# First projections with two groups in flight and the weight folding behind them; node entry by pairs of groups

## The edit

The folding loses its phase: its loads are issued behind those of x, its matrix products and scalings run in the projection phase after the eighth group, and its store ends that phase. x is loaded by groups. The projection of q and k writes two sets of banks in turn, that of v one bank, and ScalarE instead of VectorE takes v out; q and k heads are transposed 128 rows at a time rather than 64; the bias of the output projection is added by GpSimd. The loops are written out. A new function `enter_nodes` replaces `between` ahead of the feed-forward stages: VectorE works on statistics of 1024 tokens at a time, and norms two tiles of each four while ScalarE norms the other two. The first unit's node stays in SBUF (tile `xk`), and its weights `w1` are loaded in that phase, so the attention begins with no load of them.

```diff
-def fold_weights(nc, banks, wraw, scal, bias, wf_dram):
+def project_first(nc, banks, xres, ident, x_dram, wqkv, temp_rows, proj_b, qk_dram, v_dram, wraw, scal, bias, wf_dram):
...
+        qk_bank, v_bank, x_bank, turn_bank = ((1, 2), (7, 0)), 3, 4, (5, 6)
+        fold_bank, sum_bank = (4, 3, 1, 2, 7, 0), 4
...
+                def load_x(j):
+                    sp.dma_start(x_rows(j), x_dram.rearrange("(t p) d -> p t d", p=P)[:, 4 * j:4 * j + 4, :]
+                                 ).then_inc(x_loaded[j], 16)
+                load_x(0)
+                sp.dma_start(wt[:, :], wqkv).then_inc(w_loaded, 16)
+                load_x(1)
+                sp.dma_start(trow[:, :], temp_rows).then_inc(loaded, 16)
+                sp.dma_start(pb[:, :], proj_b).then_inc(loaded, 16)
+                for j in range(2, NG):
+                    load_x(j)
+                sp.dma_start(sc[:, :, :], scal).then_inc(raw_loaded, 16)
+                sp.dma_start(be[:, :, :], bias).then_inc(raw_loaded, 16)
                 for c in range(NODES):
+                    sp.dma_start(raw[:, c, :], wraw[c]).then_inc(raw_loaded, 16)
...
                 sp.wait_ge(cbias_out, 1)
+                sp.dma_start(wf_dram.rearrange("c p n -> p c n"), wf[:, :, :]).then_inc(wf_stored, 16)
...
                 def project(j):
                     pe.wait_ge(xT_copied, j + 1)
+                    wait(pe, qkn_ready, j - 1)
+                    wait(pe, v_out, j)
+                    for m in range(3):
+                        out = v_bank if m == 2 else qk_bank[j % 2][m]
+                        for t in range(4):
+                            mm = nc.tensor.matmul(banks[:, out, t * C:(t + 1) * C], xT[j % 2][:, t * P:(t + 1) * P],
                                                   wt[:, m * C:(m + 1) * C], start=True, stop=True)
                     mm.then_inc(qkv_done, 1)
+                def turn_heads(j):
+                    pe.wait_ge(qkn_ready, j + 1)
+                    wait(pe, heads_ready, j)
+                    for qk in range(2):
                         for t in range(4):
+                            mm = nc.tensor.transpose(banks[:, turn_bank[qk], t * P:(t + 1) * P], qkn[j % 2][:, t, qk, :],
+                                                     ident[:, :])
                     mm.then_inc(turned, 1)
...
+                pe.wait_ge(w_loaded, 16)
+                for j in range(NG):
+                    turn_x(j)
+                    if j > 1:
+                        turn_heads(j - 2)
+                    project(j)
+                turn_heads(NG - 2)
+                pe.wait_ge(raw_loaded, 16 * (NODES + 2))
+                pe.wait_ge(xT_copied, NG)
+                fold(0)
+                pe.wait_ge(v_out, NG)
+                fold(1)
+                fold(2)
+                fold(3)
+                turn_heads(NG - 1)
+                fold(4)
+                fold(5)
+                pe.wait_ge(vbias, NODES)
+                pe.wait_ge(prepared, NODES)
+                for c in range(NODES):
+                    nc.tensor.matmul(banks[:, sum_bank, 400 + c:401 + c], wf[:, c, WF_O:WF_O + P], bv[:, c:c + 1],
+                                     start=True, stop=True).then_inc(cbias, 1)
...
+                variance(0)
...
+                for j in range(NG):
+                    normalise(j)
+                    if j + 1 < NG:
+                        variance(j + 1)
+                    if j > 0:
+                        scale_heads(j - 1)
+                scale_heads(NG - 1)
+                dve.wait_ge(raw_loaded, 16 * (NODES + 2))
+                for c in range(NODES):
+                    fold(c)
+                dve.wait_ge(cbias, NODES)
+                dve.wait_ge(prepared, NODES)
+                nc.vector.tensor_tensor(wf[:, :, WF_CB], banks[:, sum_bank, 400:400 + NODES], bq[:, :], ALU.add
+                                        ).then_inc(cbias_out, 1)
...
+                def copy_turned(j):
+                    act.wait_ge(xT_done, j + 1)
+                    wait(act, qkv_done, j - 1)
+                    nc.scalar.activation(xT[j % 2][:, :], banks[:, x_bank, :], ACT.Copy).then_inc(xT_copied, 1)
...
+                def take_v(j):
+                    at = j % 2
+                    wait(act, v_stored[at], 32 * (j // 2))
+                    for hg in range(2):
+                        op = nc.scalar.activation(
+                            vt[at][:, hg, :, :, 0:D1],
+                            banks[:, v_bank, :].rearrange("p (t c) -> p t c", c=C)[:, :, 64 * hg:64 * hg + 64].rearrange(
+                                "p t (h d) -> p t h d", d=D1), ACT.Copy)
+                    op.then_inc(v_out, 1)
+                def take_heads(j):
+                    at = j % 2
+                    act.wait_ge(turned, j + 1)
+                    wait(act, stored[at], 64 * (j // 2))
+                    nc.scalar.activation(heads[at][:, 0, :], banks[:, turn_bank[0], :], ACT.Identity, scale=tscale[:, 0:1])
+                    nc.scalar.activation(heads[at][:, 1, :], banks[:, turn_bank[1], :], ACT.Copy).then_inc(heads_ready, 1)
+                ln.root(nc, act, 0)
+                act.wait_ge(temp, 1)
+                act.wait_ge(const, 4)
+                for j in range(NG):
+                    copy_turned(j)
+                    if j + 1 < NG:
+                        ln.root(nc, act, j + 1)
+                    if j > 0:
+                        norms(j - 1)
+                        take_v(j - 1)
+                    if j > 1:
+                        take_heads(j - 2)
+                norms(NG - 1)
+                take_v(NG - 1)
+                take_heads(NG - 2)
+                take_heads(NG - 1)
...
+                for j in range(NG):
+                    pool.wait_ge(x_normed, j + 1)
+                    nc.gpsimd.tensor_tensor(x_rows(j), x_rows(j), pb[:, None, :].to_broadcast([P, 4, C]), ALU.add
+                                            ).then_inc(biased, 1)
+                pool.wait_ge(raw_loaded, 16 * (NODES + 2))
+                for c in range(NODES):
+                    nc.gpsimd.tensor_scalar(wf[:, c, WF_Q:WF_Q + P], raw[:, c, 0:P], sc[:, c, 0:1], None, ALU.mult)
+                    nc.gpsimd.tensor_scalar(wf[:, c, WF_O:WF_O + P], raw[:, c, 6 * P:7 * P], sc[:, c, 3:4], None, ALU.mult)
+                    nc.gpsimd.tensor_scalar(bq[:, c:c + 1], be[:, c, 0:1], sc[:, c, 0:1], None, ALU.mult).then_inc(prepared, 1)
...
         @block.tensor
         def _(pe):
             if ffn:
-                pe.wait_ge(s.loaded, load_count)
                 pe_wide(b_banks(("k", 0)), (w1[:, WF_K:WF_K + P], xk)).then_inc(s.b_filled, 1)
-                pe_wide(b_banks(("qh", 0)), (w1[:, WF_QH:WF_QH + P], xq)).then_inc(s.b_filled, 1)
+                pe_wide(b_banks(("qh", 0)), (w1[:, WF_QH:WF_QH + P], xk)).then_inc(s.b_filled, 1)
                 pe.wait_ge(s.b_taken, rb.count_ahead(("k", 0)))
-                pe_turned(b_banks(("v", 0)), xv, w1[:, WF_V:WF_V + P]).then_inc(s.b_filled, 1)
+                pe_turned(b_banks(("v", 0)), xk, w1[:, WF_V:WF_V + P]).then_inc(s.b_filled, 1)
...
-            sp_load(sp, 0, 0, None)
+            if not ffn:
+                sp_load(sp, 0, 0, None)
...
+def enter_nodes(nc, banks, xres, ident, tag, nodes, wf_dram, w1, xk):
+    with ExitStack() as ctx:
+        ph = Phase(nc, ctx, tag)
+        NP = NG // 2
...
+        def tiles_of(q):
+            return slice(8 * q, 8 * q + 8)
+        def node_tile(q):
+            return xk if q == 0 else xT[q % 2]
+        with nc.Block() as block:
+            @block.sync
+            def _(sp):
+                sp.dma_start(w1[:, :], wf_dram[0][:, 0:W1_N]).then_inc(w_loaded, 16)
+                for q in range(NP):
+                    sp.wait_ge(copied, 2 * q + 2)
+                    sp.dma_start(nodes[q], node_tile(q)[:, :]).then_inc(stored[q % 2], 16)
+                for k in range(2):
+                    sp.wait_ge(stored[k], 16 * (NP // 2))
+                sp.wait_ge(w_loaded, 16)
+            @block.tensor
+            def _(pe):
+                for j in range(NG):
+                    pe.wait_ge(low, j + 1)
+                    pe.wait_ge(high, j + 1)
+                    wait(pe, copied, j - 3)
+                    for t in range(4):
+                        mm = nc.tensor.transpose(banks[:, j % 4, t * P:(t + 1) * P], xn[j % 4][:, t, :], ident[:, :])
+                    mm.then_inc(turned, 1)
+            @block.vector
+            def _(dve):
+                def variance(q):
+                    at = tiles_of(q)
...
+                    nc.vector.tensor_scalar(var_eps[:, at], mean_var[:, at, 1], 1e-5, None, ALU.add).then_inc(var_ready, 1)
+                def scales(q):
+                    at = tiles_of(q)
+                    dve.wait_ge(dev_ready, q + 1)
+                    nc.vector.reciprocal(rdev[:, at], dev[:, at]).then_inc(rdev_ready, 1)
+                    dve.wait_ge(rdev_ready, q + 1)
```

(189 more changed lines are left out.)

204 lines of the change are left out of this document (63 added, 141 removed).

## The computation

```python
x = x + attn_a(layernorm(x), qkv_w, temperature, proj_w, proj_b)   # x: 4 x 1024 x 128, 16 heads of 8, q and k scaled to unit length
x = x + ffn(layernorm(x), ...)                                     # the same weights both times
x = x + scan(layernorm(x), ...)                                    # selective state space scan
x = x + ffn(layernorm(x), ...)

# ffn: six nodes, each an attention over 1024 tokens, 8 heads of 16
nodes = {-1: inputs}
for c in range(6):
    q = ew[c, 0] * (nodes[in_q] @ We[eq] + be[eq])
    k = ew[c, 1] * (nodes[in_k] @ We[ek] + be[ek])
    v = ew[c, 2] * (nodes[in_v] @ We[ev] + be[ev])
    nodes[c] = act_w[c] * mha(q, k, v, Wq[c], Wk[c], Wv[c], Wo[c]) + q
return layernorm(nodes[5]) * ln_g + ln_b
```

## Where the time went without the edit

| what | value |
|---|---|
| time, median of 3 runs | 6106.34 us (6105.9 to 6107.55) |
| the profiled execution: its time, its span | 6105.6 us, 6103.6 us |
| TensorE's granted clock, mean of the span | 0.963 |
| busy share of the span: PE, DVE, ACT, POOL | 92%, 84%, 71%, 24% |
| row maxima on DVE in the feed-forward attention (line 896) | 6144 instructions, 3795.6 us |
| exponentials on ACT in the feed-forward attention (line 735) | 3072 instructions, 2977.1 us |

### Profiler output for the unedited kernel

The page is one execution under the profiler, slowest core; times in us unless marked ns, Lnnn a source line. Parts: engine busy times, 40 slices in busy tenths (PEclk is TensorE's granted clock), DMA queues, the critical chain, the costliest instruction groups (busy, mean ns, idle before and its releaser), DMA issues. The chain is left out here.

```text
span 6103.6 us, 105513 instructions
## 1 busy us (share of the span) xinstructions
PE 5638.2 (92%) x40004; PEld 1742.0 (29%) x40004; DVE 5129.5 (84%) x8768; ACT 4329.1 (71%) x5084; POOL 1444.1 (24%) x1659
## 2 busy tenths in 40 slices
PE   5799987999999999999996775999999999999996
PEld 4122222222222222222222332222222222222221
DVE  4899966888888888888875996888888888888885
ACT  2477774777777777777774554677777777777774
POOL 0122201212212212212204985212212212212211
PEclk8799997999999999999997997899999999999998
DMA  3222203222222122122112333222222122122121
GB/s 125 80 77 77 66 23 98 66 83 93 64 84 93 63 86 93 61 88 93 62 45 67 123 121 104 69 84 93 63 86 93 62 87 93 62 87 90 63 77 51
DMA packets 275289, 487.07 MB, mean 80 GB/s; under 512 B 82004, under 2 KB 103636, under 8 KB 273764
## 3 DMA queue, kind: packets, MB, share of 16 engines
q1 hardware_dynamic: 272868, 477.24, 24.6%
q10 hardware_dynamic: 1920, 3.15, 0.2%
HBM read 219.29 MB, written 48.91 MB: 44 GB/s over the span
## 5 line engine op out<-in xcount | busy, mean ns | idle before, releaser
L896 DVE TENSOR_REDUCE ffn_half_max<-banks 128x1 f32<-128x512 f32 x6144 | 3795.6, 679 | 545.4 <-PE banks L605 517.4
L735 ACT ACTIVATE ffn_probs<-banks 128x1024 f32<-128x1024 f32 x3072 | 2977.1, 1021 | 696.7 <-PE banks L622 675.1
L622 PE MATMUL banks<-ffn_q_stack,ffn_k_stack 64*128 64x512 bf16 (+1 forms) x12288 | 2434.8, 379 | 31.1 <-ACT ffn_probs L735 4.1
L605 PE MATMUL banks<-ffn_k_stack,ffn_q_stack 64*128 64x512 bf16 x6144 | 2154.8, 386 | 32.7 <-DMA ffn_q_stack<-ffn_q_parts 26.7
L634 PE MATMUL banks<-ffn_probs,ffn_v 128*32 128x512 f32 x12288 | 1635.6, 605 | 0.0
L622 PEld LDWEIGHTS banks<-ffn_q_stack,ffn_k_stack 64*128 64x128 bf16 (+1 forms) x12288 | 728.1, 94 | 1537.6 <-ACT ffn_probs L735 1044.3
L605 PEld LDWEIGHTS banks<-ffn_k_stack,ffn_q_stack 64*128 64x128 bf16 x6144 | 571.0, 94 | 900.7 <-DVE ffn_half_max L896 686.8
L867 POOL CAST ffn_max_parts<-ffn_negmax 128x16 bf16<-128x16 f32 x192 | 37.9, 198 | 2827.2 <-DVE ffn_negmax L901 2827.2
L896 DVE TENSOR_REDUCE first_half_max<-banks 128x1 f32<-128x512 f32 x1024 | 631.9, 679 | 43.9 <-PE banks L605 41.7
L735 ACT ACTIVATE first_probs<-banks 128x1024 f32<-128x1024 f32 x512 | 497.7, 1021 | 130.3 <-PE banks L622 127.9
L622 PE MATMUL banks<-first_q_stack,first_k_stack 64*128 64x512 bf16 (+1 forms) x2048 | 402.8, 380 | 10.0 <-ACT first_probs L735 3.6
(11 more groups left out here) (224 smaller groups left out, 3733.2 us busy)
## 6 DMA issues: line engine op xcount, KB each, us to landing
ffn_k_stack<-ffn_k_parts SPq DMA_DIRECT2D x576, 128.0 KB, 2.6
ffn_q_stack<-ffn_q_parts SPq DMA_DIRECT2D x560, 128.0 KB, 2.4
scan_c_dma<-scan_bc SPq DMA_DIRECT2D x64, 512.0 KB, 3.8
ffn_xk<-node_values SPq DMA_DIRECT2D x48, 512.0 KB, 4.6
ffn_xq<-node_values SPq DMA_DIRECT2D x48, 512.0 KB, 5.6
ffn_xv<-node_values SPq DMA_DIRECT2D x48, 512.0 KB, 7.2
ffn_oT<-ffn_ctx_sb SPq DMA_DIRECT2D x768, 32.0 KB, 2.0
ffn_xr<-node_values SPq DMA_DIRECT2D x48, 512.0 KB, 4.3
```

Source lines behind the costliest of these rows:

```text
L605: nc.tensor.matmul(a_bank(key), qs[pa][rows, 4 * b + pair, qb * P:(qb + 1) * P], ks[pa][rows, 4 * b + pair, half * HALF:(half + 1) * HALF] ...
L622: return nc.tensor.matmul(out[:, b, :], ks[p][rows, at, kb * P:(kb + 1) * P], qs[p][rows, at, (g % 2) * HALF:(g % 2 + 1) * HALF], start=ma ...
L735: nc.scalar.activation(probs[:, at:at + 2, :], b_banks(key), ACT.Exp).then_inc(s.b_taken, 1)
L896: nc.vector.tensor_reduce(half_max[:, g % 2, r % 2, (r % 8) // 2, b, r // 8:r // 8 + 1], a_bank(key), AX.X, ALU.max, negate=True).then_inc ...
```

## On the chip

Change in run time: -1.7%.

| what | before | after |
|---|---|---|
| time, median of 3 runs | 6106.34 us | 6004.84 us (6001.74 to 6007.54) |
| ratio of the times | | 0.9833, 95% interval 0.9811 to 0.9855 |
| span of the profiled execution | 6103.6 us | 5999.9 us |
| granted clock of TensorE, mean of the span | 0.963 | 0.966 |

A forecast was written before the change was run, and what follows sets the result against it. The change was taken to act in three short stretches that nothing overlaps, the start and two node entries. Savings of 54 us and twice 18.5 us (37 us) sum to 91 us, so 6015 us; range 5998 to 6036 us.

The forecast's parts named there:

- the cycle of a group: Projection phase before the first attention: 6.9 us from projection's start to norms' end, plus 0.8, 0.8 and 0.9: 9.4 us.
- The start: Stretch before the first attention: claimed to end near 106 us instead of 160, 54 us saved.
- The first projection: Projection phase before the first attention: its first projection was put at about 13.5 us.
- The tail: After the eighth group's norms at 86.2 us: scaling heads 3, folding on VectorE 9, store and barrier 7.9 us.
- the predicted chain: Projection to norms' end, next group's transpose, copy and root, v out of its one bank: 9.4 us per group.
- The entries: Both node entries, first statistics to first projection: about 24 us instead of 42.5, saving 18.5 us each, twice 37 us.
- A lower clock in the attention units: Unchanged attention units running 2% longer at a lower TensorE clock: about 110 us, time 6125 us; chance of slower 0.02.

## Afterwards

### Why the prediction was right, and where its cycle was off

**The main cause.** The kernel became 101.5 us faster, ratio 0.9833 (0.9811 to 0.9855). In the traces 62.1 us of this lie ahead of the first attention and 39.2 us in the two entries into the nodes. The largest part is the folding of the weights, which no longer stands in front of the first projections but behind them. Put back as a phase of its own, with all else as changed, it made the kernel 35.3 us slower (6040.13 us); about 31 us of this are its place, 39.2 us in front less 8.6 us of tail, and 4.4 us are projections that happened to run slower in that run. The second group in flight comes next, for which q and k have two sets of banks: with one group in flight the kernel took 6022.47 us, 17.6 us more, and the cycle of a group went back from 8.46 to 11.15 us, that of the kernel before. From the first load of x to the first projection it took 17.7 us before and 8.8 us after. That falls together with the loading of x by groups, but no run alters that alone.

**The start: 106 us predicted, 98.0 us measured.** The first projection was put at 13.5 us and began at 11.8 us. The tail was right: scaling of the heads, folding on VectorE, and store with barrier were taken as 3, 9 and 7.9 us, and were 2.6, 8.7 and 7.7 us. Ahead of it the last group took 7.9 us from its projection to the end of its norms, not 6.9, as that projection took 5.46 us.

**The step that failed: the cycle of a group.** The prediction held that the next projection must wait for the single bank of v, which ScalarE empties after the norms, and made 9.4 us of that chain with a projection of 4.4 us. Measured were 8.46 us, which over seven cycles is 6.6 us of the 8 us by which the start was missed. Three things stand in its place.

First, the projection's length is not one number. It took 2.92 us in three of the eight groups, where the granted clock was 1.00, and 4.5 to 5.5 us in the other five. In four of these the clock over the projection was 0.50 to 0.62; the first took 4.79 us at a shown 1.00.

Second, the rest of the predicted chain was put at 5.0 us and took 4.1 to 4.5 us. In the run in which only this chain was left (VectorE norms a group before it scales older heads) the cycle was 9.14 us, near the 9.4 us, but by luck: all its projections were slow, 4.8 us in the mean.

Third, the predicted chain is a ring, as it closes on itself once per group, and there is another ring of nearly the same length. It goes through VectorE, which scales the heads of one group before it norms the next. With v taken out ahead of the norms, so that the predicted chain was opened, the cycle was 8.36 us whatever the projection took. Opening either ring alone gained 1.5 us or lost 4.8 us at the start; opening both brought the cycle to 5.86 us and the kernel to 5985.77 us. In the changed kernel the predicted chain sets the cycles with a slow projection (8.6 to 9.55 us), and VectorE's ring those with a fast one: there the transpose of the next group waits 0.32 us for VectorE's norm after the projection has ended, and the cycle is 7.81 us, which is the 8.36 us less the 0.5 us of v. That last assignment rests on the traces: in the run that opened VectorE's ring alone no projection was fast.

**The entries: 18.5 us predicted for each, 19.8 and 19.4 us measured.** The prediction took 24 us from the first statistics to the first projection; it was 22.7 us, and VectorE needed 3.8 us for a pair of groups where 4.3 us was put. With the first unit's weights and node loaded again after the barrier the kernel took 6022.61 us: the loads were worth 8.4 and 9.1 us. The rest, 11.4 and 10.3 us, is left for the norm by pairs of groups on two engines.

**What stood against it.** A lower clock in the attention units would have made the kernel slower. It did not come: in the feed-forward attentions the granted clock was 0.99 before and after, and they took 0.6 and 1.4 us longer, less than the first attention differs between traces (748.5 to 751.2 us over the eight kernels).

### What to carry to other kernels

A phase whose result is needed only much later can be issued behind the loads of the first phase and computed in its tail; its worth is the front that it gives up, less what it adds to the tail (39.2 less 8.6 us here). Before a pipeline is given more buffers, draw every ring that the engines' listed orders close, not only the one through the scarce buffer: here two rings of about 8 us stood side by side, either change alone gained next to nothing, and both together took the cycle to 5.86 us, near VectorE's own work of 5.1 us. Where a stage is short of TensorE work, price its matrix products at either clock.

### What was not expected of the hardware

The granted clock of TensorE differed between cycles of the same program with the same waits. A projection is 12 products, which the profile records as 24 matmul instructions. Behind idle times of 2.85 to 3.05 us it took 2.92 us in three groups of the changed kernel and 4.5 us in two. The cycles that they opened had a granted clock of 1.00 and of 0.76 to 0.80. It was 1.00 in the cycle from 30.28 us, after one in which TensorE was busy 6.70 of 9.55 us, and it fell in the cycle from 45.90 us, after two in which it was busy 4.45 of 7.81 us. But with only VectorE's order changed (a group normed ahead of older heads) it was 0.83 in a cycle behind 2.85 us of idle time, after one in which TensorE was busy 7.14 of 9.99 us. With v also taken out ahead of the norms TensorE was busy about 4.2 of 5.1 to 5.5 us, and the clock stayed at 1.00. So these runs do not tell beforehand which level a cycle gets.

The two lengths, 2.92 us at 1.00 and 5.46 us at 0.50 (the stretch of the eighth projection), are near a ratio of two, as for the levels 2.4 and 1.2 GHz. The Trainium skill ("TensorE: Matmul & The Clock Gate", section "What's actually happening") says that the clock is gated to full or half rate and that the 1.2 GHz state is the default which activity releases. The trace agrees on the two rates, with these 2.92 and 5.46 us; what releases the full rate no run here isolates.
